# Four end buffers, early loads of the shared parts, and an earlier last step of the first set in a two-layer mixture-of-experts kernel

## The diff under test

The last set's four batches get a space each: the two that there were, a new `yy3` with `table` (the recurrence's table) for its shared part, and one laid over `zp` (the rows waiting to be scattered). The sum is built in place of the shared part in the two new ones. For the last set, the load of the shared part is a stage of its own, YA; it waits for the last D1 (the recurrence branch's last product), the last scatter of `xs`, the stores of the shared parts and, in the order of SyncE's work, the last load of weights. YF of the last set loads the pairs alone. FU of batch 3 (the first set's last) is queued right behind its FS, no longer behind the FS of batch 4. The scheduler's model of YF goes from 8 to 5.5 us, YA is put at 2 us, and the `PULL` values stay.

```diff
-    _k = int(SET_OF[1][_b] == NQ - 1 and (_b - SETS[-1][0]) % 2 == 0)
+    _k = (_b - SETS[-1][0] + 1) % 4 if SET_OF[1][_b] == NQ - 1 else 0
...
-        "YF": "SP 8", "FS": "ACT 2.45 DVE 3.45", "FU": "ACT 1.05 DVE 2.48", "OU": "SP 2.8"}
+        "YF": "SP 5.5", "YA": "SP 2", "FS": "ACT 2.45 DVE 3.45", "FU": "ACT 1.05 DVE 2.48", "OU": "SP 2.8"}
...
-        fin += [("FU", (k,)) for k in range(done, b)]
+        fin += [("FU", (k,)) for k in range(done, b + (b == SETS[-1][0] - 1))]
...
+    "ya": [("YA", (b,)) for b in SETS[-1]],
...
-        last = B - 1 if END_BUFFER[b][:2] == (1, 0) else b
-        out += [(("CS", (B - 1,)), "DVE"), (("D1", (last, 1)), "DVE"), (("SS", (last, 0)), "SP"), (("SS", (last, 1)), "SP")]
+        out += [(("CS", (B - 1,)), "DVE")]
+        out += [(("YA", i), "SP")] if h1 == NQ - 1 else [(("D1", (b, 1)), "DVE"), (("SS", (b, 0)), "SP"), (("SS", (b, 1)), "SP")]
+    elif on == ("YA", "SP"):
+        out = [(("D1", (B - 1, 1)), "DVE"), (("SS", (B - 1, 0)), "SP"), (("SS", (B - 1, 1)), "SP"), (("LW", (NQ - 1, LAST[-1])), "SP")]
+        out += [(("FS", (END_BUFFER[b][2],)), "DVE")] if END_BUFFER[b][1] else []
...
+        yy3 = sb("yy3", [P, T, 2 * P])
...
+        ain3 = table[:].rearrange("p (t n) -> p t n", n=P)
+        spare = zp[:].rearrange("p z t n -> p (z t n)")
+        yy4, ain4 = spare[:, 0:2 * S].rearrange("p (t n) -> p t n", n=2 * P), spare[:, 2 * S:3 * S].rearrange("p (t n) -> p t n", n=P)
+        ends = ((yy[:, :, 0:2 * P], ain[:], zr[:]), (yy2[:], ain2[:], zr2[:]), (yy3[:], ain3, ain3), (yy4, ain4, ain4))
...
+            def shared_in(b):
+                k, n, before = END_BUFFER[b]
+                if n:
+                    sp.wait_ge(fy_ready, before + 1)
+                for c in range(NC):
+                    sp.wait_ge(sh_out[c], 16 * (b + 1))
+                sp.dma_start(ends[k][1].rearrange("p t n -> p (t n)"), shd[b]).then_inc(yy_in[k], 16)
...
-                    if n == 0 and k == 0:
+                    if b == 0:
                         sp.wait_ge(f_ready, B)
-                    elif n == 0:
+                    if q < NQ - 1:
+                        shared_in(b)
+                    sp.dma_start(ends[k][0], yv[q][b - SETS[q][0]]).then_inc(yy_in[k], 16)
+                elif s == "YA":
+                    b = i[0]
+                    if b == SETS[-1][0]:
                         read_out(sp, "D1", (B - 1, 1))
-                    for c in range(NC):
-                        sp.wait_ge(sh_out[c], 16 * (B if k and n == 0 else b + 1))
-                    if n:
-                        sp.wait_ge(fy_ready, before + 1)
-                    yt, at = ((yy[:, :, 0:2 * P], ain), (yy2[:], ain2))[k]
-                    sp.dma_start(yt, yv[q][b - SETS[q][0]]).then_inc(yy_in[k], 16)
-                    sp.dma_start(flat(at[:]), shd[b]).then_inc(yy_in[k], 16)
+                        all_scattered(sp, NQ - 1)
+                        for c in range(NC):
+                            sp.wait_ge(sh_out[c], 16 * B)
+                    shared_in(b)
```

More of the change, by code:

```diff
@@ L192, in chains @@
             "turn": [("T3", (b, c)) for b in every for c in range(NC)], "rank": rank1, "lru": lru, "mlp1": mlp1,
-            "shared": [("SS", (b, c)) for b in every for c in range(NC)], "yf": [("YF", (b,)) for b in every],
+            "shared": [("SS", (b, c)) for b in every for c in range(NC)], "yf": [("YF", (b,)) for b in every], "ya": [("YA", (b,)) for b in SETS[-1]],
             "fin": fin + [("FU", (B - 1,))], "out": [("OU", (b,)) for b in every]}
@@ L469, in schedule @@
         for k in queue:
-            place[k] = tail[k] + PULL.get(p, 0.0)
+            place[k] = tail[k] + PULL.get(p, 0.0) + PULL.get(f"{p}.{k[1][0]}", 0.0)
         if not left[queue[0]]:
@@ L795, in fused_kernel @@
         wl_in, wl_ready = sem("wl_in"), sem("wl_ready")
-        yy_in = [sem(f"yy_in{k}") for k in range(2)]
+        yy_in = [sem(f"yy_in{k}") for k in range(4)]
         gl_ready, gate_th, gate_ready = sem("gl_ready"), sem("gate_th"), sem("gate_ready")
@@ L1766, in _ @@
                     k, n, _ = END_BUFFER[b]
-                    y = (yy, yy2)[k]
+                    y = ends[k][0]
                     act.wait_ge(yy_in[k], 32 * (n + 1) + (0 if k else 32 * B))
@@ L1774, in _ @@
                     act.wait_ge(fy_ready, b + 1)
-                    z = (zr, zr2)[END_BUFFER[b][0]]
-                    a_(z[:], z[:], ACT.Silu).then_inc(fy_silu, 1)
+                    z = ends[END_BUFFER[b][0]][2]
+                    a_(z, z, ACT.Silu).then_inc(fy_silu, 1)
         @block.vector
@@ L2367, in _ @@
                     q, n, before = END_BUFFER[b]
-                    y, a, z = ((yy, ain, zr), (yy2, ain2, zr2))[q]
+                    y, a, z = ends[q]
                     dve.wait_ge(yy_in[q], 32 * (n + 1) + (0 if q else 32 * B))
@@ L2376, in _ @@
                     dve.wait_ge(fy_scaled, b + 1)
-                    v.tensor_tensor(z[:], z[:], y[:, :, 0:P], ALU.add).then_inc(fy_ready, 1)
+                    v.tensor_tensor(z, z, y[:, :, 0:P], ALU.add).then_inc(fy_ready, 1)
                 elif s == "FU":
@@ L2380, in _ @@
                     ts = slice(b * T, (b + 1) * T)
-                    z = (zr, zr2)[END_BUFFER[b][0]]
+                    z = ends[END_BUFFER[b][0]][2]
                     dve.wait_ge(fy_silu, b + 1)
-                    do(v.tensor_tensor(z[:], z[:], res[:, ts, :], ALU.mult))
-                    v.tensor_tensor(xz[:, ts, :], xz[:, ts, :], z[:], ALU.add).then_inc(fx_ready, 1)
+                    do(v.tensor_tensor(z, z, res[:, ts, :], ALU.mult))
+                    v.tensor_tensor(xz[:, ts, :], xz[:, ts, :], z, ALU.add).then_inc(fx_ready, 1)
 def kernel(**inputs):
```

## The program it belongs to

```python
x = L0_attn_inputs
xn = _layernorm(x)
x = x + _L0_attn_ref(xn, ...) * _silu(_L0_ffn_ref(xn, ...))
xn = _layernorm(x)
s = _L1_attn_ref(xn, ...)
# _L1_ffn_ref(xn): top 2 of 8 experts and the mean of 2 shared ones
scores = softmax(xn @ gate_w + gate_b)
weights, indices = top_k(scores, 2)
routed = sum(weights[..., None] * take_along_axis(out_bted, indices[..., None], axis=2), axis=2)
shared = _swiglu_stacked(xn, sw1, sb1, sw2, sb2, sw3, sb3).mean(axis=0)
x = x + s * _silu(shared + routed)
```

## Baseline

| what | before |
|---|---|
| median of 3 runs, us | 1239.12 (1236.44 to 1242.61) |
| profiled execution: own time, us | 1240.42 |
| profiled execution: span of the trace, us | 1238.4 |
| TensorE busy | 1009.7 us (82%) |
| VectorE busy | 813.2 us (66%) |
| ScalarE busy | 696.5 us (56%) |
| GpSimd busy | 637.4 us (51%) |
| mean granted TensorE clock, of full speed | 0.92 |
| mean DMA rate, GB/s | 154 |

### Its profile

How to read it: one execution, slowest core, us unless ns; L and a number is a source line. 1 busy time by engine, 2 the same in 40 slices (tenths; PEclk the granted TensorE clock), 3 DMA queues, 4 the chain that set the end, 5 groups by cost and what they waited for, 6 DMA issues and landing times. The chain is left out here.

```text
span 1238.4 us, 21768 instructions
## 1 busy us (share of the span) xinstructions
PE 1009.7 (82%) x6457; PEld 877.6 (71%) x6457; DVE 813.2 (66%) x2614; ACT 696.5 (56%) x1313; POOL 637.4 (51%) x811
## 2 busy tenths in 40 slices
PE   3278678799999987689999979888999999978740
PEld 3277677588988875567778768777888888867640
DVE  6999887156755845458784686877565665664428
ACT  5245644947665545587886538583454644643314
POOL 0375537777755676443736372314724775455630
PEclk9588879799999988889999989999999999989975
DMA  9273256245433436734422236345532446896646
GB/s 307 82 142 119 68 175 187 80 148 153 139 90 112 136 89 218 237 109 144 162 81 76 82 112 206 114 152 178 148 121 80 129 149 200 301 307 213 218 158 221
DMA packets 114459, 190.15 MB, mean 154 GB/s; under 512 B 18008, under 2 KB 75368, under 8 KB 113640
## 3 DMA queue, kind: packets, MB, share of 16 engines
q1 hardware_dynamic: 96168, 151.17, 40.5%
q0 software_dynamic: 18176, 37.60, 8.8%
HBM read 130.92 MB, written 68.40 MB: 161 GB/s over the span
## 5 line engine op out<-in xcount | busy, mean ns | idle before, releaser
L1263 POOL DMA_INDIRECT ys<-yo,yidx x312 | 307.6, 986 | 336.1 <-DVE yo L2250 163.3
L1039 POOL DMA_INDIRECT xs<-zp,sli x256 | 259.2, 1012 | 181.6 <-DVE sli L1854 106.9
L1290 PEld LDWEIGHTS bank<-ew,hid 128*128 128x128 f32 x1248 | 158.1, 200 | 24.6 <-ACT hid L1690 10.8
L1290 PE MATMUL bank<-ew,hid 128*128 128x129 f32 (+1 forms) x1248 | 164.0, 285 | 13.9 <-ACT hid L1690 7.8
L1290 PE MATMUL bank<-lf,hid 128*128 128x128 f32 x1024 | 126.0, 284 | 13.7 <-DVE hid L2354 11.8
L1290 PEld LDWEIGHTS bank<-lf,hid 128*128 128x128 f32 x1024 | 123.5, 200 | 18.7 <-DVE hid L2354 9.7
L1699 ACT ACTIVATE hid<-bank,ew 128x256 f32<-128x256 f32 (+1 forms) x108 | 59.5, 568 | 109.5 <-PE bank L1282 85.3
L1477 PE MATMUL bank<-xt,ew 128*128 128x256 f32 (+1 forms) x216 | 80.9, 508 | 19.2 <-ACT hid L1690 7.1
L1280 PE MATMUL bank<-xhi,ew 128*128 128x256 f32 (+1 forms) x216 | 79.1, 366 | 18.3 <-DMA ew<-wall 9.3
L2245 DVE TENSOR_TENSOR yo<-bank,ew 128x258 f32<-128x258 f32 x78 | 31.3, 422 | 91.5 <-PE bank L1290 47.6
L2250 DVE TENSOR_TENSOR yo<-bank,ew 128x256 f32<-128x256 f32 (+1 forms) x54 | 29.3, 542 | 88.0 <-PE bank L1290 77.0
(11 more groups left out here) (369 smaller groups left out, 2435.0 us busy)
## 6 DMA issues: line engine op xcount, KB each, us to landing
ew<-wall SPq DMA_DIRECT2D x54, 706.0 KB
ew<-wall SPq DMA_DIRECT2D x54, 322.5 KB
xg<-xs SPq DMA_DIRECT2D x48, 260.0 KB, 3.2
yy<-ys SPq DMA_DIRECT2D x8, 1032.0 KB, 5.4
yy<-ys SPq DMA_DIRECT2D x8, 1024.0 KB, 6.0
xg<-xs SPq DMA_DIRECT2D x60, 130.0 KB, 3.1
ys<-yo,yidx POOLq DMA_INDIRECT x312
xs<-sel_in SPq DMA_DIRECT2D x32, 130.0 KB, 3.3
```

Source lines behind the costliest of these rows:

```text
L1039: g.indirect_dma_start(xs[SET_OF[layer][b]], bass.IndirectOffsetOnAxis(ap=sli[:, c, t:t + 1], axis=0), zp[:, n % ZR, k, :], None).then_inc ...
L1263: g.indirect_dma_start(ys[q], bass.IndirectOffsetOnAxis(ap=yidx[:, u % YR, j:j + 1], axis=0), yo[:, u % 2, j, 0:w], None).then_inc(ysd[u % ...
L1290: ins = mm(bank[:, o * n:(o + 1) * n], hid[:, h, j * P:(j + 1) * P], w(k), start=(k == 0), stop=(k == len(slots) - 1))
```

## Forecast, written ahead of the run

After the last scatter only end work was left: loads, VectorE with a little ScalarE, and the store. Savings of 1.9 + 1.1 + 2.4 = 5.4 us took 1239.1 to about 1233.7 us, between 1224 and 1246.

## On the chip

About level: a run takes 0.40% more time than it did.

The kernel after the change takes 1242.02 us (median of 20 runs, 1234.61 to 1248.36) against 1237.33 us before (20 runs). The ratio is 1.0040, with a 95% interval of 1.0023 to 1.0058: 2.8 to 7.2 us slower. The profiled execution took 1242.29 us, its span is 1240.3 us, and the mean granted clock is 0.92, as before. Busy times are 1010.1 us for TensorE (before 1009.7), 812.3 for VectorE (813.2), 696.1 for ScalarE (696.5) and 636.8 for GpSimd (637.4): no engine does more work.

What follows compares the result with a forecast made beforehand.

Steps and rivals of the forecast that it cites:

- 512 KB less to wait for: At the end, the first batch waits for 1,024 KB instead of 1,536 KB; 512 KB at 274 GB/s saves 1.9 us.
- no wait before the last batch: At the end, four spaces let all pairs load at once, so VectorE's 1.14 us wait before the last batch goes.
- FU(3) out of the way: The first set's last batch, two operations begun at 1210.65 us amid the end work, moves ahead of it: 2.4 us saved.
- The first term: At the end, the first batch's shorter wait, 512 KB less at 274 GB/s: 1.9 us saved.
- the other two terms: At the end, VectorE's 1.14 us wait before the last batch gone, and the first set's last batch moved ahead: 2.4 us.
- Small swaps, worth a few microseconds either way: In the rest of the program, every engine's order is computed again from changed lengths; swaps expected, a few microseconds either way.
- strongest way to slower: In the middle, a swap leaves TensorE waiting for an expert's weights or hidden tile, costing about 8.96 us: 1243 us.
- moves ahead of it: 2.4 us: The first set's last batch, its two operations amid the end work, goes ahead of the end work, saving 2.4 us.
- The DMA share there leaves room: Shared loads could slow the last scatters, but the DMA share, 0.12 from 1190 to 1200 us, leaves room.

Runs made afterwards that it cites:

- Half an order: The kernel before with only SyncE's order, or only the other engines' order, from the schedule with YF at 5.5 us: 1254.44 us and 1258.59 us.

## Afterwards

### Why the prediction was wrong

**The main cause.** The kernel became slower because the order of the work in the middle came out worse. There, some 95 to 140 us before the last scatter of expert outputs lands, the first set's batches are finished (loaded, weighed, added up) among the last set's expert tiles. TensorE waits for experts' hidden tiles (the middle result of an expert, which VectorE gates) that VectorE does only after a batch's finish: 15.8 us of such waits after, 4.0 before. The stretch from VectorE's last tile of a shared part to its last full expert tile, called the middle here, grew from 108.5 to 118.3 us. Most of it comes from one number, the scheduler's modelled length of YF (the load that a batch's finish starts with), lowered from 8 to 5.5 us: the kernel before with that number alone took 1241.63 us against 1237.23 (ratio 1.0040, 1.0008 to 1.0071), its middle 5.6 us longer; with the number put back, the change's middle fell by 5.6 us. With FU(3), the last finishing step of the first set's last batch, put back behind the weighing of the next batch as well, the kernel took 1234.48 us against 1237.27 (0.9990, 0.9968 to 1.0012), and the middle was 110.0 us. So without its new order the change is about level.

**The end: right in sum.** Forecast were 5.4 us, from 512 KB less to wait for (1.9), no wait before the last batch (1.1), and FU(3) out of the way (2.4). The stretch from the first load of pairs to the end fell from 38.4 to 32.6 us, 5.8 us. The first term was a little too large: from that load to VectorE's first work it was 5.5 us instead of 7.0, so 1.5. VectorE's own stretch fell from 27.8 to 23.4 us, 4.3 where the other two terms make 3.5; the rest of it was not forecast.

**"Small swaps, worth a few microseconds either way": the step that failed.** The prediction saw that the order would be computed anew and put the cost of that at zero, plus or minus a few microseconds. In the traces the new number alone costs 5.6 us in the middle and the moved FU(3) 2.7 to 4.2 more (against the run with FU(3) back, and against the kernel before); none of it is a gain there. The modelled length also holds for the first set, whose loads had not become shorter: batch 1's pairs, issued at 1062.66 us in the trace after, kept VectorE until 1071.60 us, 8.9 us later. With 5.5 us in the model the finish was put ahead of a hidden tile, sooner than its load lands, and VectorE works in order. The Trainium skill (Perfetto Trace Analysis, Tensor Engine Instruction) says that DVE, ACT and GPSIMD are strict FIFO; the trace agrees: the hidden tile stands behind that finish, and TensorE's wait for it is 3.9 us. VectorE itself waited only 1.4 us for that load; the rest of the delay is the work of the finish, on VectorE and on ScalarE. Behind the finish of batch 2 TensorE waits 5.1 us (2.0 before).

The prediction's strongest way to slower was this mechanism: a swap that leaves TensorE waiting for an expert's weights or hidden tile, at 1243 us. It was named and left out of the forecast. That its price lies so near the measured 1242.02 us is luck: it was borrowed from a wait of 8.96 us for a load at the end, which has nothing to do with the hidden tiles.

**FU(3) "moves ahead of it: 2.4 us": half of a sum.** The prediction took the 2.4 us of FU(3) out of the end as a gain. They were saved there (35.0 against 32.6 us). The work was not free where it went: VectorE did it between the weighing of batch 3 and a hidden tile, in the run with the model's number put back with a wait of 1.12 us for silu, and TensorE waited 3.72 us; the middle there is 2.7 us longer than with FU(3) back in its old place. The place where the work landed was not priced.

**"The DMA share there leaves room": wrong place.** The prediction held that the shared loads, moved ahead, would not slow the last scatters, since the DMA engines were busy for only 0.12 of the time from 1190 to 1200 us. That share belongs to the last 10 us before the last scatter lands. The shared loads have no reason to wait for that stretch: they start right behind the last weights, 18.6 us before that landing, beside other scatters. They filled the DMA engines for 7 us at 391 GB/s; the stretch of the last scatters went from 19.3 to 22.8 us, 1.4 of it before VectorE could refill its output tile and 2.1 in a tile that TensorE did at the lower clock. With the four loads issued after the last scatter the stretch was 19.7 us. The Trainium skill (DMA: Bandwidth & Descriptors, Queues, rings and completion order) says that each DMA engine takes turns between the queue rows that have work for it; the trace agrees so far as it shows this: with SyncE's four loads under way, the wait for a scatter was 6.83 us instead of 5.47.

**The sum.** In the traces, +9.8 us in the middle, +3.5 in the scatters and -5.8 in the end make +7.5 us, where the medians of 20 runs differ by 4.7 (2.8 to 7.2) and the two profiled executions by 1.9, since that of the kernel before reached the middle 5.5 us later. The traces are one execution each, and stretches of the same order differ between them by a microsecond or more; what a stretch is worth is known no better than that.

### What to carry to other kernels

Where a program sets the order of the engines' work from modelled lengths, every modelled length in a diff is a change of the whole kernel; compare the two orders before the change itself is priced, and give one number to each kind of transfer, not to two. Work that is moved off the end has a price where it lands: on an engine that works in order, look for what stands behind it, and who waits for that. A transfer moved ahead starts as soon as its queue allows, not where the profile shows room.

### What was not expected of the hardware

Half an order is far worse than either whole one: 17 and 21 us, against 4.4 for the whole new order.

With the 2 MB of early loads came more than the delay of the scatter. The tile behind the delay, 20 matrix instructions, ran at a granted clock of 0.50 in the kernel after, where it had been 1.00 in the kernel before, and took 5.6 us instead of 3.6. In the three traces with early loads this stretch took 4.8 to 5.6 us, at clocks of 0.50 to 0.67. In four of the five without them it took 3.6 us, at 0.97 to 1.00; but in the fifth, the kernel before with the engines' new order alone, it took 5.1 us at 0.57. In the kernel after, the clock had fallen before TensorE's pause (0.52 from 1190.9 to 1193.4 us), and with the loads issued late a pause of 2.5 us was followed by 1.00. So what brought the clock down is not shown.

Executions with all but the same order up to there reached the middle up to 5.5 us apart, which is more than the change is worth.
